# Reordering the ramp of an attention stage: query products, value fold, fold copies and row maxima

## The diff under test

TensorE makes the third query product ahead of the first score, into banks 7 and 6 instead of the turned banks. The value fold follows the first score, and the sums for the output bias move from ahead of the fold to behind the second score. ScalarE copies both halves of the fold ahead of its first exponential; VectorE copied one half before. VectorE reduces the maxima of units 0 and 1 one after the other, and the evictions of the value product and of the fourth query product, and the reciprocals, move around them. Two groups of three idle matmuls are dropped: the one ahead of the first value product, and the one behind the first transposition, each with its wait for exponentials.

```diff
--- before.py
+++ after.py
@@ -329,8 +329,8 @@
     z_folded = sem("z_folded")
     wqk_ready = sem("wqk_ready")
     qq_bias_ready = sem("qq_bias_ready")
-    wz_by_act = sem("wz_by_act")
-    wz_by_dve = sem("wz_by_dve")
+    wz_ready = sem("wz_ready")
+    bias_out_summed = sem("bias_out_summed")
     out_bias_ready = sem("out_bias_ready")
     xn_ready = sem("xn_ready")
     scores_ready = sem("scores_ready")
@@ -355,7 +355,7 @@
                13: ("ln", 0)}
 
     def product_banks(kind, n):
-        if kind == "qq" and n in (1, 3):
+        if kind == "qq" and n in (1, 2, 3):
             return (banks[2], banks[3]) if n == 1 else (spare, banks[6])
         return turned
 
@@ -497,17 +497,14 @@
 
         take("qq", 0)
         take("qq", 1)
+        take("qq", 2)
         row_max(0)
-        take("qq", 2)
-        dve.wait_ge(z_folded, 1)
-        nc.vector.tensor_copy(wz[:, :, 1, :], z_fold[1]).then_inc(wz_by_dve, 1)
+        row_max(1)
+        dve.wait_ge(bias_out_summed, 1)
         nc.vector.tensor_tensor(out_bias[:, :], par0("bo"), bias_out, ALU.add).then_inc(out_bias_ready, 1)
         invert_sums(0, 0)
-        row_max(1)
+        take("z", 0)
         invert_sums(0, 1)
-        dve.wait_ge(out_bias_ready, 1)
-        take("z", 0)
-        invert_sums(1, 0)
         take("qq", 3)
         for g in range(UNITS):
             m, v = divmod(g, HP)
@@ -520,7 +517,7 @@
             if g + 1 < UNITS:
                 if g == UNITS - 2:
                     low_inputs(nc, dve, shared, 0)
-                for h in range(2) if g > 0 else (1,):
+                for h in range(2):
                     invert_sums(g + 1, h)
             if 0 < m < B - 1 and v in (1, 2):
                 add_residual(m - 1, v - 1)
@@ -592,15 +589,16 @@
 
         take("qq", 0)
         take("qq", 1)
+        take("qq", 2)
+        act.wait_ge(z_folded, 1)
+        for h in range(2):
+            nc.scalar.copy(wz[:, :, h, :], z_fold[h]).then_inc(wz_ready, 1)
         exps(0, 0)
-        take("qq", 2)
         exps(0, 1)
-        act.wait_ge(z_folded, 1)
-        nc.scalar.copy(wz[:, :, 0, :], z_fold[0]).then_inc(wz_by_act, 1)
+        take("z", 0)
         exps(1, 0)
-        take("z", 0)
+        take("qq", 3)
         exps(1, 1)
-        take("qq", 3)
         for g in range(UNITS):
             m, v = divmod(g, HP)
             if g > 0:
@@ -734,16 +732,12 @@
 
         product("qq", 0)
         product("qq", 1)
+        pe.wait_ge(qq_bias_ready, 2)
+        product("qq", 2)
         score(0)
-        wait_taken("qq", 0)
-        product("qq", 2)
         pe.wait_ge(loaded0[2], 16)
 
-        pe.wait_ge(qq_bias_ready, 2)
-        for v in range(HP):
-            for rows in HALF:
-                nc.tensor.matmul(bias_out[rows], wo[:, v, :], bv[:, v:v + 1], start=v == 0, stop=v == HP - 1,
-                                 skip_group_check=True)
+        wait_taken("qq", 2)
         for v in range(HP):
             for h, copy in HALF_PAIRS:
                 ins = nc.tensor.matmul(z_fold[h][HALF[copy], v, :], wv[HALF[h], v, :], wo[HALF[h], v, :],
@@ -751,11 +745,13 @@
         ins.then_inc(z_folded, 1)
         score(1)
 
-        pe.wait_ge(probs_ready, 4)
-        shared.keep_clock(nc, banks[1], 3)
-        pe.wait_ge(wz_by_act, 1)
-        pe.wait_ge(wz_by_dve, 1)
-        wait_taken("qq", 2)
+        pe.wait_ge(wz_ready, 2)
+        for v in range(HP):
+            for rows in HALF:
+                ins = nc.tensor.matmul(bias_out[rows], wo[:, v, :], bv[:, v:v + 1], start=v == 0, stop=v == HP - 1,
+                                       skip_group_check=True)
+        ins.then_inc(bias_out_summed, 1)
+        wait_taken("qq", 0)
         product("z", 0)
         pe.wait_ge(out_bias_ready, 1)
         product("qq", 3)
@@ -778,10 +774,6 @@
                 if g > 0:
                     attend(g - 1)
                 turn(g)
-            if g == 0:
-
-                pe.wait_ge(probs_ready, 8)
-                shared.keep_clock(nc, banks[2], 3)
         attend(UNITS - 1)
 
     return Layer(sync, gpsimd, vector, scalar, tensor)
```

## What the kernel has to compute

```python
# x, ctx: (32, 64, 256); 8 heads of 64 channels
mu, var = input.mean((1, 2)), input.var((1, 2))          # per sample
xn = (input - mu) * rsqrt(var + 1e-5) * gamma + beta
q  = Wq @ xn + bq                                        # (512, 256) per sample
k, v = split(Wkv @ ctx + bkv)
att = softmax((q * c**-0.25).T @ (k * c**-0.25))         # per head, 256 x 256
x = input + Wo @ concat_heads(att @ v.T) + bo
# then: RWKV time mixing and channel mixing on x
...
```

## Baseline

| quantity | value |
|---|---|
| time, median of 3 runs | 120.59 us (120.59 to 123.49) |
| the profiled execution's own time | 120.72 us |
| its span on the slowest core | 118.9 us (118.3 to 118.9 over the cores) |
| busy share PE / DVE / ACT / POOL | 89% / 74% / 59% / 40% |
| chain that ended last, by engine | PE 57%, DVE 21%, ACT 8%, issue 7%, DMA 3%, POOL 2% |
| chain, costliest lines | scores L690 10%, attended values L730 8%, idle matmuls L143 6%, transpositions L710 5%, exponentials L566 5% |
| granted TensorE clock, page, every slice | 9 (90% or more of full) |

### One profiled run, no edit

How to read it: one execution, slowest core, us unless ns; L and a number is a source line. 1 busy time by engine, 2 the same in 40 slices (tenths; PEclk the granted TensorE clock), 3 DMA queues, 4 the chain that set the end, 5 groups by cost and what they waited for, 6 DMA issues and landing times.

```text
span 118.9 us, 2669 instructions; the slowest of 8 cores (118.3 to 118.9 us)
## 1 busy us (share of the span) xinstructions
PE 106.3 (89%) x936; PEld 70.8 (59%) x940; DVE 88.0 (74%) x213; ACT 69.8 (59%) x216; POOL 48.0 (40%) x103
## 2 busy tenths in 40 slices
PE   5998879999999899997997997989988999889990
PEld 2256646576765556555555753856857798644980
DVE  0345849687877668869769759899799999678852
ACT  4033579688988788867899856333443206524830
POOL 0000155084846653938676700004797795000000
PEclk9999999999999999999999999999999999999999
DMA  3965999700000000000000000000000000000002
GB/s 47 288 152 139 356 288 335 241 0 8 0 8 0 0 0 0 8 0 0 6 3 0 0 6 0 0 0 0 0 0 8 0 0 0 0 0 0 0 6 88
DMA packets 1981, 5.91 MB, mean 50 GB/s; under 512 B 432, under 2 KB 1584, under 8 KB 1840
## 3 DMA queue, kind: packets, MB, share of 16 engines
q1 hardware_dynamic: 1680, 5.40, 15.3%
q10 hardware_dynamic: 288, 0.33, 0.8%
HBM read 5.47 MB, written 0.26 MB: 48 GB/s over the span
## 4 chain that ended last, share of the span: by engine, by line
PE 57%; DVE 21%; ACT 8%; issue 7%; DMA 3%; POOL 2%; DVEq 0%; ACTq 0%
PE psum L690 10%; PE psum L730 8%; PE psum L143 6%; PE psum L710 5%; ACT probs L566 5%; DVE neg_max L453 4%; PE psum L670 3%; DMA X<-x_dram 3%; PE psum L1371 3%; PE psum L660 3%; DVE s L1049 3%; PE psum L1261 2%; DVE xj L971 2%; DVE a L1038 2%; PE psum L1442 2%
## 5 line engine op out<-in xcount | busy, mean ns | idle before, releaser
L387 POOL TENSOR_SCALAR probs<-probs,recip 128x256 f32<-128x256 f32 x64 | 29.6, 481 | 26.1 <-DVE recip L459 26.1
L566 ACT ACTIVATE probs<-psum,neg_max 128x256 f32<-128x256 f32 x64 | 29.7, 476 | 2.4 <-DVE neg_max L453 2.3
L453 DVE TENSOR_REDUCE neg_max<-psum 128x4 f32<-128x1024 f32 x16 | 19.5, 1219 | 2.2 <-PE psum L690 2.2
L730 PE MATMUL psum<-pT,z 128*64 128x256 f32 x128 | 17.2, 391 | 1.7 <-DVE pT L483 1.5
L690 PE MATMUL psum<-cd,qq 64*128 64x256 f32 x128 | 18.0, 397 | 0.4 <-ACT qq L575 0.2
L143 PE MATMUL psum<-idle 128*128 128x512 bf16 x42 | 12.7, 439 | 2.8 <-ACT probs L566 1.2
L730 PEld LDWEIGHTS psum<-pT,z 128*64 128x64 f32 x128 | 8.0, 136 | 9.9 <-issue 5.4
L945 POOL TENSOR_TENSOR rs<-r,s 128x256 f32<-128x256 f32 x15 | 11.5, 773 | 4.7 <-ACT r L1172 2.2
L566 ACT ACTIVATION_READ_ACCUMULATOR probs<-psum,neg_max 128x1 f32 x64 | 13.3, 207 | 0.0
L690 PEld LDWEIGHTS psum<-cd,qq 64*128 64x128 f32 x128 | 11.9, 186 | 2.1 <-issue 0.7
L710 PEld LDWEIGHTS psum<-ident,probs 64*128 64x128 f32 x256 | 9.4, 138 | 6.0 <-issue 5.8
(11 more groups left out here) (146 smaller groups left out, 167.9 us busy)
## 6 DMA issues: line engine op xcount, KB each, us to landing
params_sb<-params_dram SPq DMA_DIRECT2D x1, 3888.0 KB, 14.9
cd<-ctx_dram SPq DMA_DIRECT2D x2, 256.0 KB, 5.9
params_sb<-params_dram SPq DMA_DIRECT2D x1, 322.5 KB, 6.6
params_sb<-params_dram ACTq DMA_DIRECT2D x1, 260.0 KB, 4.4
X<-x_dram SPq DMA_DIRECT2D x1, 256.0 KB, 4.0
out_dram<-X SPq DMA_DIRECT2D x2, 128.0 KB, 1.9
params_sb<-params_dram ACTq DMA_DIRECT2D x1, 65.0 KB, 3.7
state_sb<-state_dram SPq DMA_DIRECT2D x1, 32.0 KB, 1.7
```

The lines of the kernel that those rows point to most:

```text
L387: nc.gpsimd.tensor_scalar(row, row, recip[:, s, n:n + 1], 1.0, ALU.mult, ALU.mult)\
L453: nc.vector.tensor_reduce(neg_max[:, g % 2, :], both_scores(g), mybir.AxisListType.X, ALU.max, negate=True)\
L566: nc.scalar.activation(probs[:, g % PROBS, h, q, :], scores(g, h)[:, q * C:(q + 1) * C], ACT.Exp, bias=neg_max[:, s, n:n + 1], accum_out=s ...
L730: ins = nc.tensor.matmul(acc[m % 2][HALF[h]], z[:, m, k, 2 * v + h, :], pT[:, g % 2, h, k, :], start=v == 0 and k == 0, stop=v == HP - 1 a ...
```

## Forecast, written ahead of the run

The prediction took TensorE's chain to bound attention, with ScalarE setting the pace from score 2 on. A ramp lead of 1.0 to 1.3 us gave 120.59 - 1.15 = about 119.4 us, range 118.6 to 120.5.

## Measured

The kernel now needs 0.68% less time.

The changed kernel took 120.03 us (median of 10 runs, 119.15 to 122.95) against 120.69 us for the kernel before on the same chip (10 runs, 120.59 to 123.49). The ratio is 0.9932 with a 95% interval of 0.9915 to 0.9949, so 0.8 us less (0.6 to 1.0). The profiled execution took 119.78 us, with a span of 117.4 us on its slowest core; before it was 120.72 us with 118.9 us.

The account below looks back on a forecast made before the run.

Parts of the forecast that it names:

- TensorE's chain carries a lead to the end: Attention on TensorE: waits run almost without a break, so an earlier unit keeps its lead, 1.0 to 1.3 us.
- The third query product sticks with 0.3 us ahead of score 0: Ramp, before score 0: of 0.43 us issue about 0.3 us sticks, the rest hides behind the first eviction.
- The first exponential starts 0.6 us later: Ramp, ScalarE: first maximum near 13.5, fold copies (0.39 us each) end near 13.75, so the first exponential starts 0.6 us later.
- The value product and score 2 move ahead by 1.6 us and score 3 by 1.3 us: Ramp, TensorE: value product from 16.3 to 14.7, score 2 from 17.84 to 16.2, score 3 from 19.98 to 18.7.
- The second group of idle matmuls was worth its 0.75 us: Ramp, ahead of score 3: idle matmuls at 19.23, 0.75 us on the chain, no longer stand there.
- The granted clock stays: TensorE in the ramp: fewer gaps than the idle matmuls filled, so no clock loss expected.
- The feared loss: Ramp without idle matmuls: clock falls, some 5 us of matmuls take twice as long, time about 124; slower by over 2%: 0.04.
- The sum, 120.59 us less the ramp's lead: Whole kernel: 120.59 less 1.15 gives about 119.4 us, range 118.6 to 120.5.

## Review

### Why the prediction came out inside its range, and which of its steps failed

The main cause of the measured outcome is ScalarE's place for the two fold copies, less a loss outside the traced span. Moved ahead of the first exponentials, the copies lie in a wait that ScalarE had anyhow, 2.12 us for the first row maximum, and release the first value product earlier: it started 4.65 us after the first query product instead of 6.88 us. In the old order with only the idle matmuls taken out it started at 6.39 us, so that about 0.5 of these 2.2 us is the first idle group's and the rest the new order's. With both copies moved behind the four exponentials of unit 0 and nothing else altered, the cores that kept the full clock had spans of 118.6 to 119.0 us, against a median of 116.7 us for the changed kernel and 118.6 us before: the gain was gone. The slowest core's span fell by 1.7 us; of this the time kept 0.8 us, because its part beyond that span grew from 1.8 to about 2.7 us.

What each part cost when it alone was undone is no share of the gain: the copies 2.2 us, the second idle group 0.67 us and the third query product 0.43 us up to score 3 or 5 add up to 3.3 us, and the whole change gained 1.77 us. Two parts were not tried alone: the sums for the output bias, which stand on the chain between the copies and the value product with 0.56 us now, and VectorE's new order.

- **TensorE's chain carries a lead to the end: held.** The score of unit 5 came 1.77 us earlier on seven of the eight cores and the median span fell by 1.9 us. No later stage gave it back within the span; the eighth core lost 0.7 us of it around a stop of TensorE of 0.53 us.
- **The third query product sticks with 0.3 us ahead of score 0: mis-sized.** It delayed score 0 by 0.06 us (it started 1.40 instead of 1.34 us after the first query product), since it fills the time in which TensorE waits for ScalarE's first eviction. With the product alone back behind score 0 everything after the fold came 0.43 us later, the whole of its issue time.
- **The first exponential starts 0.6 us later: failed.** About 0.35 us of this was score 0's delay, passed on to the first maximum, and 0.25 us the copies outlasting that maximum. Neither came: the first exponential starts at the same 3.78 us after the first query product. The fold began earlier than assumed, because score 0 did and because the fold's first matmul started 0.07 us ahead of score 0's end; the two copies took 0.65 us together, not twice 0.39, and ended at 13.05 us as the maximum ended at 12.99. ScalarE's wait for the maximum was long enough to hold them.
- **The value product and score 2 move ahead by 1.6 us and score 3 by 1.3 us: too small a gain by the same error.** The value product came 2.2 us earlier, score 2 also 2.2 us, and score 3 1.77 us. From score 2 on ScalarE does set the pace, as predicted: it works without a gap up to the last exponential of unit 1, and that releases score 3.
- **The second group of idle matmuls was worth its 0.75 us: held within 0.1 us.** Put back alone into the changed kernel it cost 0.67 us. But taking both groups out of the old order gained 0.5 us only up to score 5: score 2 is late there, so that VectorE's row maximum of unit 2 holds up its eviction of the first transposition, on which the second value product waits. The full gain needed the order and the idle matmuls to change together.
- **The granted clock stays: held.** It is 1.00 in every stretch of the new ramp on all eight cores. The feared loss is real where TensorE is left idle for longer: with the copies moved behind the exponentials of unit 0 it waited 2.1 us in one stretch, and on five of eight cores the clock fell to half.
- **The sum, 120.59 us less the ramp's lead: failed at its last step.** It took the time to follow the span. The lead was 1.8 us where 1.0 to 1.3 was forecast, and the time beyond the span, which the sum left as it was, took back 0.9. The two errors partly cancel, 119.4 us forecast and 120.03 us measured, so that the time came out inside the range partly by luck. With seven waits that are already met added to TensorE's program late in the second layer, ramp and spans stayed and the time was 118.86 and 119.30 us, a ratio of 0.986 (0.981 to 0.991): the time beyond the span was back at 1.8 us, and the ramp's whole lead showed. With fifteen such waits it stayed at 2.13 and 2.45 us; why is open.

### What to carry to other kernels

On an engine that works in order, look for the wait in front of the step that everything needs, and put small work that another engine waits for into it: here 0.65 us of copies cost nothing ahead of an awaited maximum and 2.2 us behind the work that the maximum releases. Idle matmuls that are meant to keep the clock can stand on the chain themselves, as the second group did here with 0.67 us, so an order and its idle matmuls are tuned together: without them a gap of 1.24 us cost no clock here, and one of 2.1 us did on five of eight cores. Compare spans and times separately when a gain is under one per cent, for a part of the time lies outside the traced span, and here it grew by 0.9 us.

### What was not expected of the hardware

- The time beyond the slowest span went with the program: 1.75 to 1.83 us in all runs compared of the kernel before, 2.0 to 2.9 us in the changed kernel and five other altered ones, 1.76 and 1.80 us in the changed kernel with seven waits, already met, added to TensorE's program. In the profiled executions the longer times go with a packet of the instruction queue behind the last instruction; that it is the cause is not shown. The Trainium skill, in "Runtime: NRT & Kernel Launch", section "Instruction fetch mechanics", says that instructions are fetched in blocks of 16 KiB through a DMA queue of the engine's own, and that crossing a block's end is mostly hidden. The packets' size in the changed kernel's page agrees (0.11 MB in 7 packets). If the packet behind the end is the cause of the 0.9 us, that one was not hidden.
- On core 0 of the changed kernel TensorE stood for 0.53 us in the middle of a transposition, with nothing that the profile shows to wait for, while the parameters were still loading; the other seven cores did not. The timeline of core 0:

```profile
20.97 0.68 PE L708 MATMUL psum<-ident,probs 64*128 64x64 f32 x15
...
22.18 0.21 PE L708 MATMUL psum<-ident,probs 64*128 64x64 f32 x1 [0.53 <-issue]
```

  Its span is the longest of the eight, 117.4 us. An instruction packet arrives shortly before, at 19 to 20 us, later than on the other seven cores (16 to 19 us); whether it is the reason was not tried.
- With the fold copies moved behind the exponentials of unit 0, TensorE was idle for 2.13 us on core 0 and 2.15 us on core 1 ahead of the output bias sums. Core 0 then ran at a granted clock of 0.50, which is 1.2 GHz, and core 1 at 1.00, 2.4 GHz; the stretch from 18 to 20 us on core 0 and then on core 1 (PEclk stands ahead of DMA share and GB/s):

```profile
core 0: us, PE busy (x) PEld busy (x) DVE busy (x) ACT busy (x) POOL busy (x), PEclk, DMA share, GB/s
...
18.00:20.00 2.00, 2.00 (x12) 1.57 (x12) 1.25 (x3) 1.99 (x7) 0.93 (x2) 0.50 1.02 295
```

```profile
18.00:20.00 2.00, 1.08 (x20) 0.76 (x16) 1.61 (x4) 2.00 (x10) 1.10 (x3) 1.00 1.04 327
```

  Score 2 took 1.92 us on core 0 and 1.03 us on core 1. So the same gap does not always cost the clock. "TensorE: Matmul & The Clock Gate" of the Trainium skill, Part 1, lists two states of this clock, cold at 1.2 GHz and warm at 2.4 GHz. The two stretches here, at 0.50 and 1.00, agree.
